# A pixel transformer block pair: a new order of all steps on the engines

### What is the reference?

```python
# layer 0
attn_in = _adaln(x, cond, ln1_w, ln1_b, g1_w, g1_b, b1_w, b1_b)
x = _attn(attn_in, attn_in, sa_wq, sa_wkv, sa_wo, sa_bo) + x      # 16 heads of 64, 512 keys, rotary
cross_in = _adaln(x, cond, ln1_w, ln1_b, g1_w, g1_b, b1_w, b1_b)
ctx_n = _ln(context, ca_lnc_w, ca_lnc_b)
x = _attn(cross_in, ctx_n, ca_wq, ca_wkv, ca_wo, ca_bo) + x       # 32 keys, rotary
ffn_in = _adaln(x, cond, ln2_w, ln2_b, g2_w, g2_b, b2_w, b2_b)
h = jax.nn.gelu(ffn_in @ ff_w1 + ff_b1, approximate=False)
x = h @ ff_w2 + ff_b2 + x
# layer 1
h = _ada_ln(x, t, n1_w, n1_b)
x = _attn(h, h, q1, k1, v1, o1_w, o1_b, H) + x
h = _ada_ln(x, t, n2_w, n2_b)
x = _attn(h, context, q2, k2, v2, o2_w, o2_b, H) + x
h = _ada_ln(x, t, n3_w, n3_b)
x = _ff(h, ff_w1, ff_b1, ff_w2, ff_b2) + x                        # a * gelu(gate)
```

### Which lines change?

The three tables get new keys for nearly every step of both layers and of the setup. The code that issues the steps, their waits by kind, the buffers and `PERIOD` and `UNIT` stay as they are; which use of a buffer comes before which follows from the new list.

```diff
 PAIR_TIMES = {
     True: {
-        "q": (-10.024,),
-        "rot_q": (-11.188,),
-        "hi_q": (-6.894,),
-        "lo_q": (1.163,),
-        "k": (-9.419,),
-        "rot_k": (-10.347,),
-        "hi_k": (-6.261,),
-        "lo_k": (-1.954,),
-        "sm": (5.767, 7.05, 8.349, 10.212),
-        "max": (4.621, 6.113, 7.045, 11.909),
-        "exp": (6.789, 6.838, 8.233, 8.831, 9.42, 12.593, 12.594, 17.798),
-        "recip": (20.161,),
-        "spread": (20.976,),
-        "r": (28.468,),
-        "rc": (29.239,),
-        "t": (21.872, 22.797, 23.753, 24.307, 24.345, 25.423, 25.845, 26.416),
-        "tc": (22.216, 23.711, 23.751, 23.918, 24.135, 26.097, 26.263, 26.676),
-        "av": (29.155, 29.319, 29.394, 29.967),
-        "o": (32.178,),
+        "q": (-17.709,),
+        "rot_q": (-17.564,),
+        "hi_q": (-9.515,),
+        "lo_q": (-8.576,),
+        "k": (-9.61,),
+        "rot_k": (-8.662,),
+        "hi_k": (-4.401,),
+        "lo_k": (-5.758,),
+        "sm": (2.895, 3.585, 12.701, 12.774),
+        "max": (2.285, 3.471, 13.211, 13.623),
+        "exp": (6.43, 7.333, 7.469, 7.484, 13.409, 14.082, 14.145, 14.146),
+        "recip": (24.222,),
+        "spread": (24.076,),
+        "r": (27.815,),
+        "rc": (28.735,),
+        "t": (20.824, 21.598, 21.713, 22.015, 22.861, 24.368, 25.527, 26.05),
+        "tc": (20.966, 21.301, 21.612, 21.71, 22.821, 23.247, 23.986, 24.733),
+        "av": (26.586, 26.83, 30.498, 31.021),
+        "o": (31.527,),
     },
     False: {
-        "q": (-3.207,),
-        "hi_q": (-3.56,),
-        "lo_q": (-1.38,),
-        "k": (-3.103,),
-        "hi_k": (-1.163,),
-        "lo_k": (-1.085,),
-        "sm": (5.049, 7.364, 13.191, 14.074),
-        "max": (5.893, 9.128, 15.173, 15.811),
-        "exp": (8.263, 9.732, 9.879, 11.582, 15.911, 15.998, 16.502, 18.275),
-        "recip": (21.801,),
-        "spread": (21.944,),
-        "r": (26.818,),
-        "rc": (28.119,),
-        "t": (22.578, 23.109, 23.645, 23.885, 25.104, 25.66, 28.406, 30.752),
-        "tc": (22.41, 23.168, 23.253, 24.784, 25.747, 26.58, 28.563, 32.084),
-        "av": (25.689, 26.112, 31.768, 32.784),
-        "o": (37.864,),
+        "q": (-7.745,),
+        "hi_q": (-8.683,),
+        "lo_q": (-7.2,),
+        "k": (-6.259,),
+        "hi_k": (-5.841,),
+        "lo_k": (-3.76,),
+        "sm": (-2.648, 5.196, 10.342, 12.67),
+        "max": (0.666, 3.305, 11.149, 13.25),
+        "exp": (6.804, 8.027, 9.578, 9.625, 11.278, 13.278, 13.523, 14.89),
+        "recip": (20.173,),
+        "spread": (18.951,),
+        "r": (27.396,),
+        "rc": (27.786,),
+        "t": (15.421, 21.892, 22.319, 22.32, 22.393, 23.578, 26.709, 29.62),
+        "tc": (15.701, 21.116, 22.011, 22.903, 23.197, 23.569, 25.578, 28.382),
+        "av": (26.765, 26.846, 30.363, 30.533),
+        "o": (34.206,),
     },
 }
 UNIT_TIMES = {
     True: {
...
-        "turn0": (-30.412,),
-        "shift0": (-33.984,),
...
-        "v": (3.656, 14.124, 19.237, 19.324, 35.497, 64.492, 67.527, 70.47),
-        "bias0": (37.241,),
-        "out": (150.769, 151.801, 151.875, 153.645),
-        "res0": (155.11,),
-        "norm1": (155.737,),
-        "root1": (164.119, 165.151, 165.45, 166.221),
-        "normalise1": (166.816,),
...
-        "turn1": (172.063,),
-        "shift1": (172.906,),
...
-        "low1": (174.671,),
...
-        "cq": (178.589, 180.05, 187.796, 188.594, 195.929, 197.137, 201.151, 206.429),
-        "rot_cq": (177.905, 179.688, 189.862, 190.001, 198.836, 199.185, 203.076, 203.568),
-        "cs": (185.339, 195.854, 201.601, 206.799),
-        "turn_c": (186.412, 196.701, 205.445, 205.679),
-        "cmax": (188.854, 198.785, 205.49, 206.878),
-        "csub": (188.896, 194.96, 204.177, 205.201),
-        "cexp": (188.592, 198.004, 208.806, 209.895),
...
-        "cnorm": (200.787, 202.929, 206.362, 206.819),
-        "turn_p": (204.259, 205.032, 208.098, 209.811),
-        "cout": (210.592, 210.718, 210.894, 211.029),
...
-        "norm2": (210.491,),
...
-        "normalise2": (219.08,),
...
-        "turn2": (221.217,),
...
-        "gate": (228.926, 240.982, 255.464, 256.127),
-        "gelu": (229.45, 242.269, 255.383, 256.09),
-        "fout": (255.826, 256.868, 257.237, 258.775),
-        "res2": (256.096,),
...
+        "turn0": (-23.477,),
+        "shift0": (-20.921,),
...
+        "v": (1.678, 5.628, 12.381, 17.388, 31.093, 33.618, 51.585, 71.593),
+        "bias0": (31.093,),
+        "out": (153.705, 153.802, 153.803, 155.795),
+        "res0": (153.764,),
+        "norm1": (154.508,),
+        "root1": (155.352, 156.02, 156.875, 159.139),
+        "normalise1": (161.431,),
...
+        "turn1": (164.984,),
+        "shift1": (165.021,),
...
+        "low1": (162.58,),
...
+        "cq": (168.467, 177.158, 183.664, 189.02, 197.267, 199.147, 202.807, 207.465),
+        "rot_cq": (167.781, 178.192, 184.408, 188.107, 197.436, 198.229, 205.451, 206.939),
+        "cs": (182.962, 196.854, 203.824, 214.309),
+        "turn_c": (183.917, 197.237, 205.78, 214.446),
+        "cmax": (184.207, 204.03, 209.443, 217.117),
+        "csub": (181.443, 204.028, 211.756, 212.371),
+        "cexp": (190.042, 208.953, 216.471, 217.815),
...
+        "cnorm": (191.555, 209.392, 217.956, 218.797),
+        "turn_p": (200.667, 212.683, 220.574, 220.832),
+        "cout": (221.914, 222.014, 224.347, 224.407),
...
+        "norm2": (224.361,),
...
+        "normalise2": (231.266,),
...
+        "turn2": (232.385,),
...
+        "gate": (241.066, 241.564, 252.827, 252.896),
+        "gelu": (241.565, 241.683, 251.69, 251.897),
+        "fout": (253.78, 253.86, 254.388, 257.332),
+        "res2": (252.713,),
     },
     False: {
...
-        "turn0": (-17.205,),
...
-        "v": (4.178, 4.182, 19.64, 22.581, 51.811, 70.436, 86.443, 88.227),
...
-        "out": (155.741, 155.887, 156.633, 158.391),
...
-        "norm1": (159.605,),
...
-        "normalise1": (167.275,),
...
-        "turn1": (166.474,),
...
-        "cs": (168.207, 168.411, 178.501, 181.521),
...
-        "cmax": (171.252, 171.819, 183.656, 185.33),
...
-        "cout": (188.225, 188.553, 192.235, 192.388),
...
-        "turn2": (200.452,),
...
-        "gate": (203.424, 203.528, 204.371, 206.562),
...
-        "up": (204.349, 204.638, 230.967, 238.404),
...
-        "fout": (237.914, 238.738, 239.11, 240.834),
-        "res2": (243.226,),
...
+        "turn0": (-22.327,),
...
+        "v": (1.044, 2.467, 11.336, 23.477, 25.139, 36.575, 53.013, 76.01),
...
+        "out": (153.823, 154.764, 156.134, 157.19),
...
+        "norm1": (157.482,),
...
+        "normalise1": (164.734,),
...
+        "turn1": (170.547,),
...
+        "cs": (177.027, 179.515, 189.462, 195.837),
...
+        "cmax": (174.33, 179.577, 190.242, 193.468),
...
+        "cout": (205.192, 205.481, 206.933, 208.301),
...
+        "turn2": (216.466,),
...
+        "gate": (219.082, 222.881, 223.944, 238.047),
...
+        "up": (219.508, 228.747, 241.985, 243.981),
...
+        "fout": (245.603, 245.952, 247.086, 247.739),
+        "res2": (243.869,),
     },
 }
 ONCE_TIMES = {
-    ("ada", 0): (-135.703,),
...
+    ("ada", 0): (-397.776,),
...
     ("whi",): (
...
     ("wlo",): (
...
-    ("kt", 0): (-59.752, -11.212),
...
-    ("vw", 0): (-32.183, -10.482, -1.123, 2.692),
...
-    ("vwl",): (52.743, 699.019),
...
-    ("kwld",): (681.615,),
...
+    ("kt", 0): (-126.714, -95.393),
...
+    ("vw", 0): (-107.017, -19.872, -7.848, 1.373),
...
+    ("vwl",): (245.4, 777.367),
...
+    ("kwld",): (635.709,),
 }
```

More of the change, by code:

```diff
@@ L134 @@
     True: {
-        "norm0": (-48.776,),
-        "root0": (-43.523, -41.061, -40.883, -39.782),
-        "normalise0": (-37.334,),
-        "turn0": (-30.412,),
-        "shift0": (-33.984,),
-        "high0": (-17.786,),
-        "low0": (-14.723,),
-        "v": (3.656, 14.124, 19.237, 19.324, 35.497, 64.492, 67.527, 70.47),
-        "bias0": (37.241,),
-        "out": (150.769, 151.801, 151.875, 153.645),
-        "res0": (155.11,),
-        "norm1": (155.737,),
-        "root1": (164.119, 165.151, 165.45, 166.221),
@@ L148 @@
-        "normalise1": (166.816,),
-        "bias1": (207.054,),
-        "turn1": (172.063,),
-        "shift1": (172.906,),
-        "high1": (175.601,),
-        "low1": (174.671,),
-        "load": (182.341,),
-        "cq": (178.589, 180.05, 187.796, 188.594, 195.929, 197.137, 201.151, 206.429),
-        "rot_cq": (177.905, 179.688, 189.862, 190.001, 198.836, 199.185, 203.076, 203.568),
-        "cs": (185.339, 195.854, 201.601, 206.799),
-        "turn_c": (186.412, 196.701, 205.445, 205.679),
@@ L159 @@
-        "cmax": (188.854, 198.785, 205.49, 206.878),
-        "csub": (188.896, 194.96, 204.177, 205.201),
-        "cexp": (188.592, 198.004, 208.806, 209.895),
-        "csum": (191.228, 200.81, 207.071, 207.912),
-        "cnorm": (200.787, 202.929, 206.362, 206.819),
-        "turn_p": (204.259, 205.032, 208.098, 209.811),
```

(174 more changed lines are left out.)

### What does the profiler show before the change?

How to read it: one execution, slowest core, us unless ns; L and a number is a source line. 1 busy time by engine, 2 the same in 40 slices (tenths; PEclk the granted TensorE clock), 3 DMA queues, 4 the chain that set the end, 5 groups by cost and what they waited for, 6 DMA issues and landing times.

```text
span 1306.9 us, 20304 instructions
## 1 busy us (share of the span) xinstructions
PE 1191.7 (91%) x7102; PEld 762.6 (58%) x7102; DVE 807.4 (62%) x1595; ACT 887.9 (68%) x1971; POOL 526.5 (40%) x444
## 2 busy tenths in 40 slices
PE   5799998898988989888999899999999999999965
PEld 4466565465654556645556466665666666665644
DVE  4645747785477845777645865485648664674443
ACT  2577767469665687655976678679777878678711
POOL 2655546964469645596511721031013201221021
PEclk9799999999989999998999999999999999999976
DMA  5222000000000000000000002300000000000000
GB/s 182 77 76 72 21 1 25 1 2 9 2 9 1 1 1 9 9 16 3 1 25 10 25 9 46 69 1 9 9 1 1 9 9 1 1 2 1 9 1 9
DMA packets 37316, 24.80 MB, mean 19 GB/s; under 512 B 18656, under 2 KB 31328, under 8 KB 37216
## 3 DMA queue, kind: packets, MB, share of 16 engines
q1 hardware_dynamic: 36640, 22.45, 6.1%
q10 hardware_dynamic: 576, 1.05, 0.2%
HBM read 17.20 MB, written 6.29 MB: 18 GB/s over the span
## 4 chain that ended last, share of the span: by engine, by line
PE 73%; DVE 12%; issue 5%; ACT 5%; POOL 3%; DMA 1%; SPq 0%; DVEq 0%; POOLq 0%; ACTq 0%
PE pj_bank L984 16%; PE o_bank L1009 15%; PE s_pair L973 14%; PE pj_bank L852 5%; PE pj_bank L1021 5%; PE pj_bank L854 4%; PE pj_bank L853 4%; PE pj_bank L993 2%; PE pj_bank L1055 2%; DVE rot_b L1435 2%; PE pj_bank L1071 2%; DVE negmax L1447 2%; ACT arena L1212 1%; PE pj_bank L1035 1%; PE pj_bank L929 1%
## 5 line engine op out<-in xcount | busy, mean ns | idle before, releaser
L1447 DVE TENSOR_REDUCE negmax<-s_pair 128x2 f32<-128x1024 f32 x256 | 310.6, 1214 | 174.6 <-PE s_pair L973 174.2
L1222 ACT COPY arena<-pj_bank 128x512 f32<-128x512 f32 x512 | 281.4, 594 | 139.2 <-PE pj_bank L984 137.1
L1212 ACT ACTIVATE arena<-s_pair,negmax 128x512 f32<-128x512 f32 x512 | 353.4, 703 | 20.7 <-DVE negmax L1447 20.3
L984 PE MATMUL pj_bank<-ident,arena 128*128 128x128 f32 x2048 | 289.8, 283 | 9.0 <-ACT c_probsT L1258 3.8
L984 PEld LDWEIGHTS pj_bank<-ident,arena 128*128 128x128 f32 x2048 | 229.4, 143 | 92.1 <-issue 52.8
L1009 PE MATMUL o_bank<-arena,v_sb 128*64 128x512 f32 x1024 | 244.4, 607 | 0.0
L784 POOL TENSOR_TENSOR r_in<-recips,ones 128x512 f32<-128x512 f32 x64 | 66.9, 1046 | 411.6 <-DVE recips L1455 371.7
L762 POOL TENSOR_TENSOR rot_b<-rot_b,rope_cs 128x512 f32<-128x512 f32 x96 | 124.7, 1299 | 79.6 <-DVE rot_b L1435 79.6
L973 PE MATMUL s_pair<-k_hi,q_hi 64*128 64x512 f32 x512 | 130.7, 507 | 9.1 <-ACT arena L1212 8.7
L1009 PEld LDWEIGHTS o_bank<-arena,v_sb 128*64 128x64 f32 x1024 | 65.2, 137 | 115.3 <-issue 96.3
L1212 ACT ACTIVATION_READ_ACCUMULATOR arena<-s_pair,negmax 128x1 f32 x512 | 110.0, 215 | 0.0
(11 more groups left out here) (172 smaller groups left out, 1828.3 us busy)
## 6 DMA issues: line engine op xcount, KB each, us to landing
stage<-w SPq DMA_DIRECT2D x11, 256.0 KB, 2.9
vw_s<-x_new SPq DMA_DIRECT2D x8, 256.0 KB, 2.6
vw<-vw_s SPq DMA_DIRECT2D x32, 64.0 KB, 2.2
arena<-w ACTq DMA_DIRECT2D x4, 256.0 KB, 5.0
x_sb<-x SPq DMA_DIRECT2D x4, 256.0 KB, 3.5
cqT<-w SPq DMA_DIRECT2D x2, 512.0 KB, 8.6
wo<-w SPq DMA_DIRECT2D x2, 512.0 KB, 7.4
kw_s<-h_hi SPq DMA_DIRECT2D x4, 256.0 KB, 2.4
```

Of the source, the lines that this page charges most:

```text
L984: ins = pe.transpose(pj("t", g, i)[:, t * P:(t + 1) * P], probs[:, g % 2, t, head, kt * P:(kt + 1) * P], ident[:, :])
L1212: act.activation(probs[:, g % 2, t, head, :], scores("sm", g, t)[:, head, :], ACT.Exp, bias=negmax[:, g % 2, t, head:head + 1], accum_out= ...
L1222: act.copy(probsT[:, i // 2, i % 2, :], pj("t", g, i)).then_inc(S["pt_made"], 1)
L1447: dve.tensor_reduce(negmax[:, g % 2, t, :], scores("sm", g, t)[:, :, :], AX_X, ALU.max, negate=True).then_inc(S["max_made"], 1)
```

### What were the times without the change?

| | |
|---|---|
| time, median of 3 runs | 1305.99 us (1301.68 to 1308.82) |
| the profiled execution | 1308.69 us, span 1306.9 us |
| TensorE matmul busy | 1191.7 us (91%) |
| ScalarE busy | 887.9 us (68%) |
| VectorE busy | 807.4 us (62%) |
| GpSimd busy | 526.5 us (40%) |
| TensorE weight load busy | 762.6 us (58%) |
| mean granted TensorE clock | 0.96 of full speed |

### What did the forecast say?

The prediction took TensorE to set the pace: 1306 us, less 25 us won in layer 0, plus 5 us lost in layer 1, gave 1286 us, between 1258 and 1316 us.

### Did it help?

Faster: a run takes 4.2% less time than it did.

The changed kernel takes 1249.8 us (median of 4 runs, 1246.58 to 1253.73) beside 1305.1 us (median of 4 runs of the kernel before): 0.9577 of the time before, with a 95% interval of 0.9533 to 0.9621. In the profiled executions the span goes from 1306.9 to 1250.9 us, and TensorE's share of it from 91% to 93%.

What follows compares the result with a forecast made beforehand.

Steps and rivals of the forecast that it cites:

- The second layer is nearly full, and an order can't win anything there, only lose.: Layer 1, 1013 to 1078 us: TensorE busy 63.55 of 65 us at clock 1.00, so a new order could only lose.
- The short distance from the last scores to the first transpose of the probabilities costs 5 us.: Layer-1 pairs: first probability transpose follows the last scores after 2.7 plan units, before after 8.5; 5 us slower.
- Layer 0 gives back 25 us of some 54.: Four layer-0 units: 8.5 us idle and about 5 us lost clock each, some 54 us; not quite half regained, 25 us.
- Spreading the cross section takes the waits for the cross transposes off, and some of those for the normalised rows.: Layer 0, cross section over 59 plan units, not 39: removes cross-transpose waits (9.9 us), part of normalised-row waits (30.5 us).
- Setup and tail: 0.: The setup and the last unit's tail keep nearly their order, so their time changes by 0 us.

### Why was the prediction wrong?

**The outcome and its main cause.** The new order made the kernel 55 us faster, outside the forecast range of 1258 to 1316 us. TensorE sets the pace. In the profiled executions, 56.0 us apart, it stood still for 25.7 us less and was busy for 30.3 us less with the same 7102 matmuls. The main cause is that layer 0 holds TensorE up less: 19.5 us of the idle time fall away in its three intervals, and with the waits went time at the lower clock. TensorE's busy time in stretches with a granted clock of 0.50 fell from 44.8 to 22.9 us, and about half of the difference, some 11 us by estimate, is what the clock cost. Idle time and clock are thus about 37 of the 56 us, and they belong to the plan as a whole.

The second cause is that steps of the same array shape now stand together: TensorE changes its shape 557 times and not 707. Behind the first output projection, where the whole gain lies, there are 124 changes fewer, and the busy time there fell by 28.7 us, some 18 of it not the clock's. That is 0.14 us for a change, and it lies between two prices that were measured by adding changes alone: moving one step between two weighted sums cost 0.18 us of busy time for each in layer 1, at clock 1.00, and setting two score tiles apart 0.10 us in layer 0, with the clock taken out. It isn't the change from one kind of step to another as such: in a layer-1 unit neighbours of one shape but another kind (projections, transposes, cross scores, output sums) rose from 21 to 57 in the order of the steps, while its busy time fell. The Trainium skill, in "TensorEngine Tiling (Array Packing)", Key Properties, says that changing the tiling mode, not just the tile, drains TensorE; the trace agrees, with 0.33 us between matmuls across such a change and 0.23 us within a shape.

**"The second layer is nearly full, and an order can't win anything there, only lose."** This step failed in its mechanism. It read a busy share of 63.55 of 65 us as a floor. A layer-1 unit went from 139.8 to 136.0 us, 1.4 us of that from idle time and 2.5 us from busy time at clock 1.00 in both, with 89 changes of shape before and 72 after. The prediction put +5 us on this layer; its three intervals came to -12.7 us, which is half of the 36 us by which the sum of the gains missed.

**"The short distance from the last scores to the first transpose of the probabilities costs 5 us."** Wrong: in a layer-1 unit of the new order no wait of TensorE is recorded at all. The weighted sums of the pair before and the next pair's first scores stand in between, and they covered the row maximum and the exponential.

**"Layer 0 gives back 25 us of some 54."** The place was right and the size too small, which is the other half of the miss: three layer-0 intervals gave 36.0 us, and the passage into layer 1 another 7.3. The estimate counted idle time and lost clock, but it took the 8.5 us of idle time of one stretch of 65 us for that of a unit, and a unit stood still for 16.1 us. In that unit idle time fell to 10.3 us and busy time by 8.2 us. Some 6 us of these 8.2 are the clock by estimate (19.1 us of busy time at clock 0.50 before, 6.8 after), and the other 2 go with 21 changes of shape fewer, which the sum left out. Over the three intervals it is 19.5 us of idle time, some 9 of clock and some 7 of shape.

**"Spreading the cross section takes the waits for the cross transposes off, and some of those for the normalised rows."** The first is right: 9.9 us, then none. The second is wrong: 30.5 us became 36.4. And the spread alone isn't the mechanism. With the cross section alone put back to its dense place the kernel took 1341.1 us, 91 us more than the changed one; with the new unit keys of layer 0 alone on the old plan, the spread among them, it took 1381.0 us, 77 us more than the kernel before. In that second run, in which the layer-0 keys of the norms, of v and of the feed-forward part moved too, the scores waited 38.6 us for the low part of q, which the old pairs have in the plan 4.6 units ahead of the scores and the new pairs 11.5. So, as these waits have it, the old pairs can't stand the new sections, nor the new pairs the dense one.

**What the prediction didn't see.** The new plan sets the gelus side by side, so that ScalarE loads its function table 30 times and not 44. Done alone in the old plan this was worth some 7 us. The Trainium skill, in "ScalarE: Activation LUTs", What ACT_TABLE_LOAD costs, gives 1283 ns for a load and another 1380 ns of drain for each switch; the trace agrees with the first, and shows the gelu starting 1.30 us after its load began, right behind an exponential, so here the measured 1.3 us counts.

**"Setup and tail: 0."** Right: 186.66 and 186.63 us to the first output projection, 60.4 and 60.5 us behind the last. For the setup the reason given, that it keeps nearly its order, doesn't hold, and the zero is in part luck: TensorE changes shape there 73 times and not 99 and is busy for 1.6 us less, but stands still for 1.6 us more.

**What stays open.** How the 25.7 us of idle time divide among the table loads, the early projections and the spread was not separated further: single parts of the plan lose more than the whole gains, so their effects can't be added. The share of the clock is an estimate from the busy time at clock 0.50, and that waits brought this clock on is seen in single places, one of them below, but was not tested by a run.

### What carries over to other kernels?

A busy share near 100% isn't a floor: count how often neighbouring steps change the engine's mode (TensorE's array shape, ScalarE's function table), price a change from two stretches of the timeline, and an order that groups them is worth that much even where nothing waits. When a plan for several engines is remade, judge it as a whole: a section moved by itself may meet old deadlines on an engine that has no room, and its loss says nothing about the same move within the new plan. Read the gain by stage marks, such as the same step in each unit, and split it into idle time, busy time at a lower clock and busy time at full clock of the engine that sets the pace.

### What did the runs show of the hardware?

- A change of TensorE's array shape costs time that the profile counts as busy: 0.10 us between 128\*128 and 64\*128 (score tiles set apart in layer 0, clock taken out), 0.18 us between 128\*128 and 128\*64 (a transpose step between two weighted sums in layer 1, clock 1.00).
- A wait can cost more than its length. Behind the 3.31 us that TensorE stood still in the kernel before, the projections ran at the lower granted clock, 1.2 GHz: 0.50 in the stretch from 258 to 261 us, and 1.00 from 250 to 255 us.

```profile
254.22 0.39 PE L853 MATMUL pj_bank<-h_hi,cq_w_lo 128*128 128x512 f32 x1
254.45 0.40 PE L854 MATMUL pj_bank<-h_lo,cq_w_hi 128*128 128x512 f32 x1
258.15 0.76 PE L852 MATMUL pj_bank<-v_w_hi,h_hi 128*128 128x512 f32 x1 [3.31 <-DVE c_probs L1472]
258.71 0.63 PE L853 MATMUL pj_bank<-v_w_hi,h_lo 128*128 128x512 f32 x1
259.14 0.63 PE L854 MATMUL pj_bank<-v_w_lo,h_hi 128*128 128x512 f32 x1
```

The matmuls behind the wait start 0.43 us apart (258.71 to 259.14), before it 0.23 us (254.22 to 254.45).
